# Down weights kept on the chip, gate/up weights in pieces of half the size, and the smaller edits that make room for it

## The chip, the cores and the metric

The program runs on the 8 cores of one Trainium2 chip; every core runs the same instructions on its own eighth of the rows, and no core waits for another. The metric is the device time in microseconds (us) of the slowest core, median of several runs; lower is better.

Names of the engines, as in the rows: PE is TensorE (matmuls; PEld its weight loads), DVE is VectorE, ACT is ScalarE, POOL is GpSimd, SP is SyncE, which here only issues DMAs.

## The reference, cut to what matters

`x` holds 2 sequences of 16384 rows of 1024 float32 values; the scan runs along a sequence:

```
xn = (x - mean(x)) / sqrt(var(x) + 1e-5)
# recurrent branch
gu = gamma * (xn @ W_in.T + b_in)
h_t = exp(lambda_log) * h_(t-1) + gu_t            # scan along the rows
s = h @ W_out.T + b_out + xn
# gated feed-forward branch, int weights times 1/127
hid = silu(xn @ w_gate.T / 127) * (xn @ w_up.T / 127)      # 3072 wide
g = silu(hid @ w_down.T / 127)
out = x + s * g
```

## The kernel before, in words

A core has 4096 rows in 8 tiles of 512 (`NT`, `T`), and ahead of them tile 0, a warm-up of 256 rows that only fills the state of the scan. `W_in` and `W_out` are loaded once and stay in SBUF as bf16. The order on each engine is written out by hand: a recorder (`Sched`) notes each engine's instructions and waits, and a wait names a mark, that is, one earlier instruction of another engine. Five stages follow each other on PE in every tile `k`:

- T: 32 transposes (L245), 4 for each of the 8 blocks of 128 columns of the normalized rows `xnb`, into 4 PSUM banks in turn. ACT (L364) and DVE (L418) take turns to copy the banks to `xnbT`; the second four blocks wait for the copies of the first four.
- U: 64 matmuls with `winT` (L264), 8 per bank, two banks in turn, each evicted by ACT (L379) to `guT`.
- gate/up: 24 chunks `c` of 128 hidden columns, each 8 matmuls for gate (L287) and 8 for up (L295). ACT makes the silu (L390), DVE the product with up into `hbT` (L458); the scan of the recurrent branch (L425) lies between these on DVE.
- S: 8 blocks `b` (4 row groups `m` by 2 halves `n`). A block begins with a matmul with one row of weights that puts the bias `b_out` into the bank (L310), then 8 matmuls with `woutT` (L315). DVE adds the normalized rows from `xnb` (float32) and writes `s_sb` (L471). Block `b` waits for the eviction of block `b - 2`.
- D: 192 matmuls with the down weights `wdfull` (L333), row groups in the order 1, 0, 2, 3. ACT makes the silu (L348), POOL the product with `s_sb` (L527), the sum with `x` (L531) and the store of a row group (L542).

While D runs, DVE (L185 and after) and ACT (L226) normalize the next tile into `xnb`.

Three streams of DMAs matter here. SP loads the gate/up weights, 6 MB per tile in pieces of two chunks (1 MB, L504), into two buffers in turn; piece `G` waits for the last matmul that read piece `G - 2`. POOL loads the down weights, also 6 MB per tile in 4 DMAs (L513), as soon as the last D matmul of the tile before is done; then it does the second half of that tile's products and sums, stores them, waits for the stores, and loads the rows of the tile after next (2 MB, L139). At the start SP also loads the small constants; PE's first transposes and DVE's `bgam` wait for all that count on the semaphore `s_sets` (L156).

Of the kernel before, what the change touches and what calls it, by code (L numbers as in the profile page):

```python
# [18 lines left out]
NT = 8  # L19
NK = D // 128  # L20
NHC = H // 128
NGU = H // 256
WARM = 256
QINV = 1.0 / 127.0
NSETUP_G = 16 * 2
NSETUP_A = 16 * 3
NSETUP_S = 16 * 5
# [36 lines left out]
def build_nc():  # L64
# [11 lines left out]
    bout_h = di("bout", [1, D])  # L76
    mask_h = di("mask", [128, 1])
    ident_h = di("ident", [128, 128])
    ones_h = di("ones1", [1, 128], BF16)
# [7 lines left out]
    wgubuf = [sb(f"wgubuf{i}", [128, NK * 512], BF16) for i in range(2)]  # L87
    wdfull = sb("wdfull", [128, NHC * D], BF16)
    xbuf = [sb(f"xbuf{i}", [128, 4 * D], F32) for i in range(2)]
    xnb = sb("xnb", [128, 4 * D], F32)  # L90
# [18 lines left out]
    bout_sb = sb("bout_sb", [1, D], F32)  # L109
    bout_bf = sb("bout_bf", [1, D], BF16)  # L110
    mask_sb = sb("mask_sb", [128, 1], F32)
    ident_sb = sb("ident_sb", [128, 128], F32)
    ones_sb = sb("ones_sb", [1, 128], BF16)
# [9 lines left out]
    for s in ("s_x0", "s_x1", "s_out0", "s_out1", "s_wgu0", "s_wgu1",  # L123
              "s_wdf", "s_setg", "s_sets", "s_t", "s_v", "s_a", "s_g",
              "s_xh0", "s_xh1", "s_xh2", "s_seta"):
        sems[s] = ctx.enter_context(nc.semaphore(s))
# [3 lines left out]
    def walk():  # L130
# [23 lines left out]
        for src, dst in ((gam_h, gam_sb), (bin_h, bin_sb), (bout_h, bout_sb),  # L154
                         (mask_h, mask_sb), (ones_h, ones_sb)):
            O("sync", lambda eng, s=src, d=dst: eng.dma_start(d[:, :], s[:, :]),  # L156
              inc="s_sets", n=16)
# [75 lines left out]
        def tensor_tile(k):  # L233
# [5 lines left out]
            for kc in range(NK):  # L239
                if kc >= 4:  # L240
                    W("tensor", mark=("Tevac", k, kc - 4))
                elif k >= 2:
                    W("tensor", mark=("dsilu", k - 1, kc))
                for j in range(jw):
                    O("tensor", lambda eng, kc=kc, j=j: eng.transpose(  # L245
                        pb[kc % 4][:, j * 128:(j + 1) * 128],
                        xnb[:, j * D + kc * 128: j * D + kc * 128 + 128],
                        ident_sb[:, :]),
                        inc=None if j < jw - 1 else "s_t",
                        mark=None if j < jw - 1 else ("T", k, kc))  # L250
# [22 lines left out]
            for g in range(NGU):  # L273
                G = (k - 1) * NGU + g
                W("tensor", mark=("wgu", G))
                for cc in range(2):
                    c = 2 * g + cc
                    gb = 2 + 2 * (c % 2)
                    ub = 3 + 2 * (c % 2)
                    if c >= 2:  # L280
                        W("tensor", mark=("gsilu", k, c - 2))
                        W("tensor", mark=("gumul", k, c - 2))
                    elif k >= 2:
                        W("tensor", "s_a",
                          mark=("dsilu", k - 1, 3 if c == 0 else 5))
                    for kc in range(NK):
                        O("tensor", lambda eng, g=g, cc=cc, kc=kc, gb=gb: eng.matmul(  # L287
                            pb[gb][:, 0:512],
                            wgubuf[g % 2][:, kc * 512 + cc * 128: kc * 512 + cc * 128 + 128],
                            xnbT[:, kc * T:(kc + 1) * T],  # L290
                            start=(kc == 0), stop=(kc == NK - 1)),
                            inc=None if kc < NK - 1 else "s_t",
                            mark=None if kc < NK - 1 else ("gmm", k, c))
                    for kc in range(NK):
                        O("tensor", lambda eng, g=g, cc=cc, kc=kc, ub=ub: eng.matmul(  # L295
                            pb[ub][:, 0:512],
                            wgubuf[g % 2][:, kc * 512 + 256 + cc * 128: kc * 512 + 256 + cc * 128 + 128],
                            xnbT[:, kc * T:(kc + 1) * T],
                            start=(kc == 0), stop=(kc == NK - 1)),
                            inc=None if kc < NK - 1 else "s_t",  # L300
                            mark=None if kc < NK - 1 else ("umm", k, c))
# [4 lines left out]
            for b in range(8):  # L306
                m, n = b // 2, b % 2
                if b >= 2:
                    W("tensor", mark=("sevac", k, b - 2))
                O("tensor", lambda eng, b=b, n=n: eng.matmul(  # L310
                    pb[b % 2][:, 0:512], ones_sb[0:1, :],
                    bout_bf[0:1, n * 512:(n + 1) * 512],
                    start=True, stop=False))
                for kc in range(NK):
                    O("tensor", lambda eng, b=b, m=m, n=n, kc=kc: eng.matmul(  # L315
                        pb[b % 2][:, 0:512],
                        hTb[:, kc * T + m * 128: kc * T + m * 128 + 128],
                        woutT[:, kc * D + n * 512: kc * D + n * 512 + 512],
                        start=False, stop=(kc == NK - 1)),
                        inc=None if kc < NK - 1 else "s_t",  # L320
                        mark=None if kc < NK - 1 else ("S", k, b))
# [30 lines left out]
        def scalar_tile(k):  # L352
# [9 lines left out]
            for kc in range(0, NK, 2):  # L362
                W("scalar", mark=("T", k, kc))
                O("scalar", lambda eng, kc=kc, tw=tw: eng.copy(  # L364
                    xnbT[:, kc * T: kc * T + tw], pb[kc % 4][:, 0:tw]),
                    inc="s_a", mark=("Tevac", k, kc))
# [34 lines left out]
        def vector_tile(k):  # L401
# [14 lines left out]
            for kc in range(1, NK, 2):  # L416
                W("vector", mark=("T", k, kc))
                O("vector", lambda eng, kc=kc, tw=tw: eng.tensor_copy(  # L418
                    xnbT[:, kc * T: kc * T + tw], pb[kc % 4][:, 0:tw]),
                    inc="s_v", mark=("Tevac", k, kc))  # L420
# [47 lines left out]
            for b in range(8):  # L468
                m, n = b // 2, b % 2
                W("vector", mark=("S", k, b))  # L470
                O("vector", lambda eng, b=b, m=m, n=n: eng.tensor_tensor(  # L471
                    s_sb[:, m * D + n * 512: m * D + n * 512 + 512],
                    pb[b % 2][:, 0:512],
                    xnb[:, m * D + n * 512: m * D + n * 512 + 512], ALU.add),
                    inc="s_v", mark=("sevac", k, b))
# [17 lines left out]
        def sync_tile(k):  # L493
            if k == 0:
                return
            for g in range(NGU):
                G = (k - 1) * NGU + g
                if G >= 2:
                    k2, g2 = (G - 2) // NGU + 1, (G - 2) % NGU
                    W("sync", mark=("umm", k2, 2 * g2 + 1))  # L500
                src = wgu_t[:, g * 512:(g + 1) * 512].rearrange(
                    "(kc p) h -> p kc h", p=128)
                dst = wgubuf[G % 2][:, :].rearrange("p (kc h) -> p kc h", h=512)
                O("sync", lambda eng, s=src, d=dst: eng.dma_start(d, s),  # L504
                  inc=f"s_wgu{G % 2}", n=16, mark=("wgu", G))
# [10 lines left out]
        def gpsimd_tile(k):  # L516
# [7 lines left out]
            for b in ((2, 3, 0, 1, 4, 5, 6, 7) if k < NT else (2, 0, 4, 6)):  # L524
# [12 lines left out]
                if b % 2 == 1 or k == NT:  # L537
                    if k == NT:
                        W("gpsimd", mark=("comb", k, b + 1))
                    src = xbuf[p][:, m * D:(m + 1) * D]  # L540
                    dst = out_h[(k - 1) * T + m * 128: (k - 1) * T + m * 128 + 128, :]
                    O("gpsimd", lambda eng, s=src, d=dst: eng.dma_start(d, s),  # L542
                      inc=f"s_out{k % 2}", n=16,
                      mark=("store", k) if m == 3 else None)
                    if m == 0 and k < NT:
                        W("gpsimd", mark=("down_m", k, 3))
                        wd_load(k + 1)
# [8 lines left out]
        W("scalar", "s_sets", value=NSETUP_S)  # L556
        O("scalar", lambda eng: eng.copy(bout_bf[:, :], bout_sb[:, :]),
          inc="s_a", mark=("setupA",))
        DR("scalar")

        for k in range(NT + 1):
            tensor_tile(k)
            scalar_tile(k)
            vector_tile(k)
            sync_tile(k)
            gpsimd_tile(k)
        W("gpsimd", mark=("store", NT))
# [43 lines left out]
def make_in_maps(inputs):  # L611
# [16 lines left out]
            [np.ascontiguousarray(wg.T).reshape(D, NGU, 256),  # L628
             np.ascontiguousarray(wu.T).reshape(D, NGU, 256)],
# [36 lines left out]
```

How the kernel before makes its waits and increments, by code:

```python
    def play(eng, name):  # L575
        for item in sc.ops[name]:
            if item[0] == "op":
                _, make, inc, n = item
                ins = make(eng)
                if inc is not None:
                    ins.then_inc(sems[inc], n)
            else:
                _, sem, v = item
                eng.wait_ge(sems[sem], v)
```

## Time and profile before

| | |
|---|---|
| median of 3 runs | 1372.25 us (1368.17 to 1405.78) |
| span of the profiled execution, slowest core | 1370.4 us, 1.85 us under the median |
| spans of the 8 cores in it | 1355.9 to 1370.4 us |
| granted TensorE clock, mean of a core | 0.992 to 0.995 |
| PE busy | 1294.2 us, 94% of the span |
| DVE, ACT, POOL busy | 347.0, 289.9, 198.9 us |
| DMA | 190.90 MB, mean 139 GB/s |

The span runs from the first to the last instruction of the core; no other own time of that execution is given, so the difference of 1.85 us to the median is carried along as it is. A row of the chain of waits gives a start, a duration and what the end of the program depended on in that time. In a table of windows each row is a stretch with the busy time of each engine, the granted clock (1.00 is full) and the busy share of the 16 DMA engines. "<-" behind a group names what ended the idle time ahead of it.

### The profile page before, as it was taken

The page shows a single profiled execution, that of the slowest core. Times are in us where ns is not written, and L with a number is a line of the kernel's source. Part 1 is how long each engine was busy: PE and PEld are TensorE (multiplying, and loading weights), DVE is VectorE, ACT ScalarE, POOL GpSimd, SP SyncE. Part 2 cuts the span into 40 slices and gives each one's busy share as a digit, 9 for nine tenths or more (in the row PEclk, how much of TensorE's full clock was granted, in tenths as well). Part 3 has the DMA queues.
Part 4 walks back from the last instruction along what each step waited for, and adds up shares of the span by engine and source line. Part 5 has one row for each costly group of instructions (what it writes and reads, how often), then busy time and mean ns, then how long its engine had stood idle before and what let it go on. Part 6 is the DMA issues. An engine that isn't in the chain of part 4 may idle for free.

```text
span 1370.4 us, 15875 instructions; the slowest of 8 cores (1355.9 to 1370.4 us)
## 1 busy us (share of the span) xinstructions
PE 1294.2 (94%) x6032; PEld 588.9 (43%) x6032; DVE 347.0 (25%) x566; ACT 289.9 (21%) x437; POOL 198.9 (15%) x197
## 2 busy tenths in 40 slices
PE   0699999999998999989999899999999999999997
PEld 0444445444453445434454344544445444454443
DVE  1423321223112240123301233022320334012322
ACT  2521123110231112311222112221123110231100
POOL 0000021300312003210042001330031300331002
PEclk9999999999999999999999999999999999999999
DMA  9954405753067410865127640366306652065301
GB/s 209 249 159 154 123 16 176 220 173 93 31 215 219 150 62 31 261 200 153 32 62 248 203 150 14 112 229 213 123 19 189 220 160 90 31 220 178 124 1 62
DMA packets 124782, 190.90 MB, mean 139 GB/s; under 512 B 3491, under 2 KB 101923, under 8 KB 124708
## 3 DMA queue, kind: packets, MB, share of 16 engines
q1 hardware_dynamic: 101524, 103.90, 24.5%
q0 software_dynamic: 23184, 85.99, 20.2%
q8 instruction: 50, 0.82, 0.2%
q14 instruction: 24, 0.20, 0.1%
HBM read 177.29 MB, written 16.78 MB: 142 GB/s over the span
## 4 chain that ended last, share of the span: by engine, by line
PE 87%; DMA 10%; issue 1%; DVE 1%; ACT 0%; SPq 0%; ACTq 0%; DVEq 0%; POOL 0%; POOLq 0%
PE pb L333 24%; PE pb L287 21%; PE pb L295 21%; PE pb L315 9%; PE pb L264 9%; DMA wgubuf<-wgu_t 8%; PE pb L245 2%; DMA ones_sb<-ones 2%; PE pb L310 1%; DVE stats L185 0%; ACT xnb L226 0%; SPq L156 0%; ACT guT L379 0%; DVE xbuf L486 0%; ACT L230 0%
## 5 line engine op out<-in xcount | busy, mean ns | idle before, releaser
L287 PE MATMUL pb<-xnbT,wgubuf 128*128 128x512 bf16 x1536 | 367.0, 383 | 24.9 <-DMA wgubuf<-wgu_t 23.1
L295 PE MATMUL pb<-xnbT,wgubuf 128*128 128x512 bf16 x1536 | 363.7, 380 | 0.0
L333 PE MATMUL pb<-wdfull,hbT 128*128 128x512 bf16 x1536 | 332.8, 379 | 0.0
L458 DVE SCALAR_TENSOR_TENSOR hbT<-pb,siluT 128x512 bf16<-128x512 f32 x192 | 132.8, 692 | 597.7 <-PE pb L295 597.7
L287 PEld LDWEIGHTS pb<-xnbT,wgubuf 128*128 128x128 bf16 x1536 | 149.0, 98 | 214.4 <-issue 41.1
L390 ACT ACTIVATE siluT<-pb 128x512 bf16<-128x512 f32 x192 | 114.6, 597 | 567.3 <-PE pb L287 561.1
L295 PEld LDWEIGHTS pb<-xnbT,wgubuf 128*128 128x128 bf16 x1536 | 150.5, 98 | 182.8 <-issue 2.6
L333 PEld LDWEIGHTS pb<-wdfull,hbT 128*128 128x128 bf16 x1536 | 150.1, 98 | 181.4
L527 POOL TENSOR_TENSOR gslab<-gslab,s_sb 128x512 bf16<-128x512 bf16 x60 | 70.9, 1181 | 812.5 <-ACT gslab L348 805.4
L264 PE MATMUL pb<-xnbT,winT 128*128 128x512 bf16 (+1 forms) x576 | 122.1, 374 | 4.0 <-ACT guT L379 4.0
L315 PE MATMUL pb<-woutT,guT 128*128 128x512 bf16 x512 | 121.6, 381 | 0.0
L531 POOL TENSOR_TENSOR xbuf<-xbuf,gslab 128x512 f32<-128x512 f32 x60 | 74.8, 1247 | 180.0 <-issue 176.0
L264 PEld LDWEIGHTS pb<-xnbT,winT 128*128 128x128 bf16 x576 | 57.5, 100 | 65.4 <-issue 4.7
L418 DVE CAST xnbT<-pb 128x512 bf16<-128x512 f32 (+1 forms) x36 | 23.6, 662 | 242.9 <-PE pb L245 242.7
L425 DVE TENSOR_TENSOR_SCAN guT<-lam_sb,carry,guT 128x512 bf16<-128x512 f32 x64 | 82.7, 1292 | 0.0
L245 PE MATMUL pb<-ident_sb,xnb 128*128 128x128 f32 x272 | 33.8, 282 | 39.4 <-DMA ones_sb<-ones 32.5
L315 PEld LDWEIGHTS pb<-woutT,guT 128*128 128x128 bf16 x512 | 44.8, 98 | 59.9 <-issue 14.5
L379 ACT ACTIVATE guT<-pb,bgam_sb,gam_sb 128x512 bf16<-128x512 f32 (+1 forms) x72 | 54.4, 756 | 57.1 <-PE pb L264 57.1
L471 DVE TENSOR_TENSOR s_sb<-pb,xnb 128x512 bf16<-128x512 f32 x64 | 44.3, 692 | 87.5 <-PE pb L315 87.5
L348 ACT ACTIVATE gslab<-pb 128x512 bf16<-128x512 f32 x64 | 33.9, 601 | 91.4 <-PE pb L333 66.3
L210 ACT ACT_TABLE_LOAD x9 | 11.5, 1283 | 194.9 <-DVE mv L190 194.9
L364 ACT CAST xnbT<-pb 128x512 bf16<-128x512 f32 (+1 forms) x36 | 20.1, 561 | 149.9 <-PE pb L245 149.9
(29 smaller groups left out, 242.4 us busy)
## 6 DMA issues: line engine op xcount, KB each, us to landing
wgubuf<-wgu_t SPq DMA_DIRECT2D x96, 1024.0 KB, 5.8
wdfull<-wd_t POOLq DMA_DIRECT2D x32, 1536.0 KB, 18.7
out<-xbuf POOLq DMA_DIRECT2D x32, 512.0 KB, 3.0
xbuf<-xe POOLq DMA_DIRECT2D x7, 2048.0 KB, 13.1
winT<-win_t POOLq DMA_DIRECT2D x1, 2048.0 KB, 30.3
xbuf<-xe SPq DMA_DIRECT2D x1, 2048.0 KB, 26.0
woutT<-wout_t POOLq DMA_DIRECT2D x1, 2048.0 KB, 18.8
xbuf<-xe SPq DMA_DIRECT2D x2, 512.0 KB, 8.6
```

Of the source, the lines that this page charges most:

```text
L245: O("tensor", lambda eng, kc=kc, j=j: eng.transpose(pb[kc % 4][:, j * 128:(j + 1) * 128], xnb[:, j * D + kc * 128: j * D + kc * 128 + 128] ...
L264: O("tensor", lambda eng, ec=ec, kc=kc, tw=tw: eng.matmul(pb[ec % 2][:, 0:tw], winT[:, kc * D + ec * 128: kc * D + ec * 128 + 128], xnbT[: ...
L287: O("tensor", lambda eng, g=g, cc=cc, kc=kc, gb=gb: eng.matmul(pb[gb][:, 0:512], wgubuf[g % 2][:, kc * 512 + cc * 128: kc * 512 + cc * 128 ...
L295: O("tensor", lambda eng, g=g, cc=cc, kc=kc, ub=ub: eng.matmul(pb[ub][:, 0:512], wgubuf[g % 2][:, kc * 512 + 256 + cc * 128: kc * 512 + 25 ...
L315: O("tensor", lambda eng, b=b, m=m, n=n, kc=kc: eng.matmul(pb[b % 2][:, 0:512], hTb[:, kc * T + m * 128: kc * T + m * 128 + 128], woutT[:, ...
L333: O("tensor", lambda eng, c=c, m=m, n=n: eng.matmul(pb[2 * m + n][:, 0:512], hbT[:, c * T + m * 128: c * T + m * 128 + 128], wdfull[:, c * ...
L379: O("scalar", lambda eng, ec=ec, tw=tw: eng.activation(guT[:, ec * T: ec * T + tw], pb[ec % 2][:, 0:tw], AF.Identity, bias=bgam_sb[:, ec:e ...
L390: O("scalar", lambda eng, c=c: eng.activation(siluT[c % 2][:, :], pb[2 + 2 * (c % 2)][:, 0:512], AF.Silu, scale=QINV), inc="s_a", mark=("g ...
L425: eng.tensor_tensor_scan(hTb[:, ec * T: ec * T + tw], lam_sb[:, ec:ec + 1].broadcast_to([128, tw]), guT[:, ec * T: ec * T + tw], init, ALU ...
L458: O("vector", lambda eng, c=c: eng.scalar_tensor_tensor(hbT[:, c * T:(c + 1) * T], pb[3 + 2 * (c % 2)][:, 0:512], QINV, siluT[c % 2][:, :] ...
L527: O("gpsimd", lambda eng, b=b, m=m, n=n: eng.tensor_mul(gslab[b % 4][:, :], gslab[b % 4][:, :], s_sb[:, m * D + n * 512: m * D + n * 512 + ...
L531: O("gpsimd", lambda eng, b=b, m=m, n=n, p=p: eng.tensor_add(xbuf[p][:, m * D + n * 512: m * D + n * 512 + 512], xbuf[p][:, m * D + n * 51 ...
```

## The change

- The down weights are loaded once, ahead of tile 1; the 4 loads per tile go, and with them POOL's wait for the last D matmul.
- A gate/up piece is one chunk (128 columns of gate and 128 of up, 512 KB), in four buffers (`NWB`) of half the size; piece `G` waits for the matmuls of piece `G - 4`. A row of a piece is 512 bytes in DRAM where it was 1024.
- `xnb` and the identity become bf16, so the transposes and the copies behind them read and write bf16.
- The bias matmul (L310) goes. `b_out` is loaded as 128 rows of 1024 floats (512 KB where it was 4 KB), and DVE makes `x * rstd + b_out` for each row group in float32 (`resid`, two buffers) ahead of the two evictions that add it and `-mean * rstd`.
- The last instructions wait for one more store, of the tile before the last.

```
-wgubuf = [sb(f"wgubuf{i}", [128, NK * 512], BF16) for i in range(2)]
+wgubuf = [sb(f"wgubuf{i}", [128, NK * 256], BF16) for i in range(NWB)]
-xnb = sb("xnb", [128, 4 * D], F32)
+xnb = sb("xnb", [128, 4 * D], BF16)
+resid = [sb(f"resid{i}", [128, D], F32) for i in range(2)]
...
-                O("tensor", lambda eng, b=b, n=n: eng.matmul(
-                    pb[b % 2][:, 0:512], ones_sb[0:1, :],
-                    bout_bf[0:1, n * 512:(n + 1) * 512],
-                    start=True, stop=False))
...
-            W("tensor", mark=("wdload", k))
+            W("tensor", mark=("wdload", 1))
...
+                if n == 0:
+                    O("vector", lambda eng, m=m, p=k % 2: eng.scalar_tensor_tensor(
+                        resid[m % 2][:, :], xbuf[p][:, m * D:(m + 1) * D],
+                        rstd4[:, m:m + 1], bout_sb[:, :], ALU.mult, ALU.add))
+                    DR("vector")
                 W("vector", mark=("S", k, b))
-                O("vector", lambda eng, b=b, m=m, n=n: eng.tensor_tensor(
+                O("vector", lambda eng, b=b, m=m, n=n: eng.scalar_tensor_tensor(
                     s_sb[:, m * D + n * 512: m * D + n * 512 + 512],
-                    pb[b % 2][:, 0:512],
-                    xnb[:, m * D + n * 512: m * D + n * 512 + 512], ALU.add),
+                    pb[b % 2][:, 0:512], negmr4[:, m:m + 1],
+                    resid[m % 2][:, n * 512: n * 512 + 512], ALU.add, ALU.add),
...
-                if G >= 2:
-                    k2, g2 = (G - 2) // NGU + 1, (G - 2) % NGU
-                    W("sync", mark=("umm", k2, 2 * g2 + 1))
+                if G >= NWB:
+                    k2, c2 = (G - NWB) // NHC + 1, (G - NWB) % NHC
+                    W("sync", mark=("umm", k2, c2))
...
-                    if m == 0 and k < NT:
-                        W("gpsimd", mark=("down_m", k, 3))
-                        wd_load(k + 1)
```

On DVE, around stage S of tile 1, there stand before (L471 are the evictions, L185 the statistics of the next tile):

```order
L458 SCALAR_TENSOR_TENSOR hbT<-pb,siluT 128x512
L435 CAST carry<-guT 128x1 x8
L471 TENSOR_TENSOR s_sb<-pb,xnb 128x512 x8
L185 BN_STATS stats<-xbuf 128x6 x8
L190 BN_AGGR mv<-stats 128x2 x4
```

and now, with L465 the new `resid` and L470 the evictions:

```order
L452 SCALAR_TENSOR_TENSOR hbT<-pb,siluT 128x512
L429 CAST carry<-guT 128x1 x8
L465 SCALAR_TENSOR_TENSOR resid<-xbuf,rstd,bout_sb 128x1024
L470 SCALAR_TENSOR_TENSOR s_sb<-pb,negmr,resid 128x512 x2
L465 SCALAR_TENSOR_TENSOR resid<-xbuf,rstd,bout_sb 128x1024
L470 SCALAR_TENSOR_TENSOR s_sb<-pb,negmr,resid 128x512 x2
```

Four instructions of 1024 columns have come in, one ahead of each pair of evictions; PE's third block waits for the first eviction, and so for the first of them.

On POOL, at the end of tile 1, there stand before (gslab are the gates, xbuf1 the rows of tile 1):

```order
L531 TENSOR_TENSOR xbuf1<-xbuf1,gslab1 128x512
L542 DMA out<-xbuf1 128x1024
L513 DMA wdfull<-wd_t 128x6x1024 x4
L527 TENSOR_TENSOR gslab0<-gslab0,s_sb 128x512
L531 TENSOR_TENSOR xbuf1<-xbuf1,gslab0 128x512
L527 TENSOR_TENSOR gslab1<-gslab1,s_sb 128x512
```

and now:

```order
L530 TENSOR_TENSOR xbuf1<-xbuf1,gslab1 128x512
L541 DMA out<-xbuf1 128x1024
L526 TENSOR_TENSOR gslab0<-gslab0,s_sb 128x512
L530 TENSOR_TENSOR xbuf1<-xbuf1,gslab0 128x512
L526 TENSOR_TENSOR gslab1<-gslab1,s_sb 128x512
```

The four loads of down weights are gone from the middle of a tile's products and sums, which move up.

On SP, at the start, there stand before:

```order
L139 DMA xbuf<-xe 128x4x1024
L156 DMA gam_sb<-gam 128x8
L156 DMA bin_sb<-bin 128x8
L156 DMA bout_sb<-bout 1x1024
L156 DMA mask_sb<-mask 128x1
L156 DMA ones_sb<-ones 1x128
L504 DMA wgubuf<-wgu_t 128x8x512 x96
```

and now:

```order
L137 DMA xbuf<-xe 128x4x1024
L154 DMA gam_sb<-gam 128x8
L154 DMA bin_sb<-bin 128x8
L154 DMA bout_sb<-bout 128x1024
L154 DMA mask_sb<-mask 128x1
L503 DMA wgubuf<-wgu_t 128x8x256 x192
```

The load of `ones` is gone, that of `bout` has 128 rows in place of one and stands among the constants that the first transposes wait for, and the weights come in twice as many pieces.

## Rows read from the trace of the kernel before

**Rows 1.** Page, its head.
```profile
span 1370.4 us, 15875 instructions; the slowest of 8 cores (1355.9 to 1370.4 us)
```

**Rows 2.** Windows from one tile's first transpose to the next: tiles 1, 2, 4, all eight.
```profile
57.24:217.78 160.54, 159.79 (x746) 72.26 (x747) 41.99 (x76) 32.64 (x48) 10.44 (x10) 1.00 0.38 123
217.78:381.97 164.19, 161.05 (x746) 72.54 (x745) 40.75 (x66) 34.49 (x52) 25.94 (x25) 0.99 0.45 141
...
544.91:711.31 166.40, 161.31 (x746) 72.48 (x745) 40.63 (x66) 34.49 (x52) 26.81 (x25) 0.99 0.45 139
...
sum 1305.28, PE 1280.01 PEld 578.48 DVE 329.41 ACT 267.59 POOL 189.82; mean PE 160.00 PEld 72.31 DVE 41.18 ACT 33.45 POOL 23.73
```

**Rows 3.** Chain of waits in tile 2: start, duration, what.
```profile
217.78 3.49 PE pb L245 x32
221.27 13.81 PE pb L264 x64
...
255.94 6.92 DMA wgubuf<-wgu_t
...
263.21 1.89 PE pb L287 x8
...
270.35 9.34 DMA wgubuf<-wgu_t
...
280.04 3.04 PE pb L287 x8
...
323.33 0.32 PE pb L310
323.64 1.83 PE pb L315 x8
...
340.53 41.44 PE pb L333 x192
```

**Rows 4.** Windows of tile 2: gate/up, S, and 5 us after a wait.
```profile
235.10:323.30 88.20, 85.06 (x385) 37.52 (x383) 25.57 (x31) 15.11 (x25) 11.06 (x10) 0.98 0.62 193
323.30:340.50 17.20, 17.20 (x74) 6.48 (x74) 6.11 (x16) 0.00 (x0) 0.00 (x0) 1.00 0.20 62
...
280.00:285.00 5.00, 4.96 (x16) 1.96 (x17) 0.00 (x0) 0.60 (x1) 0.00 (x0) 0.66 0.44 155
```

**Rows 5.** Timeline of stage T in tile 3: start, duration, instruction, idle before.
```profile
381.81 3.66 PE L245 MATMUL pb<-ident_sb,xnb 128*128 128x128 f32 x32
382.50 0.58 ACT L364 CAST xnbT<-pb 128x512 bf16<-128x512 f32 x1 [20.01 <-PE pb L245]
...
383.82 0.69 DVE L418 CAST xnbT<-pb 128x512 bf16<-128x512 f32 x1 [0.18 <-PE pb L245]
```

**Rows 6.** Groups by form: DVE instructions of 512 columns.
```profile
L471 DVE TENSOR_TENSOR s_sb<-pb,xnb 128x512 bf16<-128x512 f32 x64 | 44.3, 692 | 87.5 <-PE pb L315 87.5
...
L486 DVE TENSOR_TENSOR xbuf<-xbuf,gslab 128x512 f32<-128x512 f32 x4 | 6.3, 1575 | 0.3
```

**Rows 7.** DMA queues and issues: KB each, median us to landing.
```profile
q1 hardware_dynamic: 101524, 103.90, 24.5%
...
wgubuf<-wgu_t SPq DMA_DIRECT2D x96, 1024.0 KB, 5.8
wdfull<-wd_t POOLq DMA_DIRECT2D x32, 1536.0 KB, 18.7
```

**Rows 8.** Timeline of POOL in tile 2.
```profile
218.39 3.32 POOL L513 DMA_DIRECT2D wdfull<-wd_t  x4 [12.08 <-PE pb L245]
...
243.49 1.51 POOL L531 TENSOR_TENSOR xbuf<-xbuf,gslab 128x512 f32<-128x512 f32 x1 [20.18 <-issue]
...
265.98 0.75 POOL L139 DMA_DIRECT2D xbuf<-xe  x1 [7.93 <-DMA out<-xbuf]
```

**Rows 9.** Timeline of the start: DVE behind the last small load.
```profile
32.36 0.17 DVE L406 TENSOR_TENSOR bgam_sb<-bin_sb,gam_sb 128x8 f32<-128x8 f32 x1 [12.51 <-DMA ones_sb<-ones]
32.74 4.84 DVE L185 BATCH_NORM_STATS2 stats<-xbuf 128x6 f32<-128x512 f32 x8 [0.21 <-issue]
```

More of the change, by code:

```diff
@@ L21 @@
 NHC = H // 128
-NGU = H // 256
 WARM = 256
+NWB = 4
 QINV = 1.0 / 127.0
@@ L26 @@
 NSETUP_A = 16 * 3
-NSETUP_S = 16 * 5
+NSETUP_S = 16 * 4
 class Sched:
@@ L75, in build_nc @@
     bin_h = di("bin", [128, NK])
-    bout_h = di("bout", [1, D])
+    bout_h = di("bout", [128, D])
     mask_h = di("mask", [128, 1])
-    ident_h = di("ident", [128, 128])
-    ones_h = di("ones1", [1, 128], BF16)
+    ident_h = di("ident", [128, 128], BF16)
     out_h = nc.dram_tensor("out", [NT * T, D], F32, kind="ExternalOutput").ap()
@@ L108, in build_nc @@
     bgam_sb = sb("bgam_sb", [128, NK], F32)
-    bout_sb = sb("bout_sb", [1, D], F32)
-    bout_bf = sb("bout_bf", [1, D], BF16)
+    bout_sb = sb("bout_sb", [128, D], F32)
     mask_sb = sb("mask_sb", [128, 1], F32)
-    ident_sb = sb("ident_sb", [128, 128], F32)
-    ones_sb = sb("ones_sb", [1, 128], BF16)
+    ident_sb = sb("ident_sb", [128, 128], BF16)
     eps_h = di_eps = nc.dram_tensor("epsv", [128, 1], F32,
@@ L124, in build_nc @@
               "s_wdf", "s_setg", "s_sets", "s_t", "s_v", "s_a", "s_g",
-              "s_xh0", "s_xh1", "s_xh2", "s_seta"):
+              "s_xh0", "s_xh1", "s_xh2", "s_seta", "s_wgu2", "s_wgu3", "s_win"):
         sems[s] = ctx.enter_context(nc.semaphore(s))
@@ L154, in walk @@
         for src, dst in ((gam_h, gam_sb), (bin_h, bin_sb), (bout_h, bout_sb),
-                         (mask_h, mask_sb), (ones_h, ones_sb)):
+                         (mask_h, mask_sb)):
             O("sync", lambda eng, s=src, d=dst: eng.dma_start(d[:, :], s[:, :]),
@@ L245, in tensor_tile @@
                     O("tensor", lambda eng, kc=kc, j=j: eng.transpose(
-                        pb[kc % 4][:, j * 128:(j + 1) * 128],
+                        pb[kc % 4][:, :].bitcast(BF16)[:, j * 128:(j + 1) * 128],
                         xnb[:, j * D + kc * 128: j * D + kc * 128 + 128],
@@ L272, in tensor_tile @@
                 return
-            for g in range(NGU):
-                G = (k - 1) * NGU + g
+            for c in range(NHC):
+                G = (k - 1) * NHC + c
                 W("tensor", mark=("wgu", G))
[L276 to L301, printed above, removed]
@@ new lines, in tensor_tile @@
+                gb = 2 + 2 * (c % 2)
+                ub = 3 + 2 * (c % 2)
+                if c >= 2:
+                    W("tensor", mark=("gsilu", k, c - 2))
+                    W("tensor", mark=("gumul", k, c - 2))
+                elif k >= 2:
+                    W("tensor", "s_a",
+                      mark=("dsilu", k - 1, 3 if c == 0 else 5))
+                for kc in range(NK):
+                    O("tensor", lambda eng, G=G, kc=kc, gb=gb: eng.matmul(
+                        pb[gb][:, 0:512],
+                        wgubuf[G % NWB][:, kc * 256: kc * 256 + 128],
+                        xnbT[:, kc * T:(kc + 1) * T],
+                        start=(kc == 0), stop=(kc == NK - 1)),
+                        inc=None if kc < NK - 1 else "s_t",
+                        mark=None if kc < NK - 1 else ("gmm", k, c))
@@ L302, in tensor_tile @@
+                for kc in range(NK):
+                    O("tensor", lambda eng, G=G, kc=kc, ub=ub: eng.matmul(
+                        pb[ub][:, 0:512],
+                        wgubuf[G % NWB][:, kc * 256 + 128: kc * 256 + 256],
+                        xnbT[:, kc * T:(kc + 1) * T],
+                        start=(kc == 0), stop=(kc == NK - 1)),
+                        inc=None if kc < NK - 1 else "s_t",
+                        mark=None if kc < NK - 1 else ("umm", k, c))
             if k == 1:
@@ L318, in tensor_tile @@
                         woutT[:, kc * D + n * 512: kc * D + n * 512 + 512],
-                        start=False, stop=(kc == NK - 1)),
+                        start=(kc == 0), stop=(kc == NK - 1)),
                         inc=None if kc < NK - 1 else "s_t",
@@ L364, in scalar_tile @@
                 O("scalar", lambda eng, kc=kc, tw=tw: eng.copy(
-                    xnbT[:, kc * T: kc * T + tw], pb[kc % 4][:, 0:tw]),
+                    xnbT[:, kc * T: kc * T + tw],
+                    pb[kc % 4][:, :].bitcast(BF16)[:, 0:tw]),
                     inc="s_a", mark=("Tevac", k, kc))
@@ L418, in vector_tile @@
                 O("vector", lambda eng, kc=kc, tw=tw: eng.tensor_copy(
-                    xnbT[:, kc * T: kc * T + tw], pb[kc % 4][:, 0:tw]),
+                    xnbT[:, kc * T: kc * T + tw],
+                    pb[kc % 4][:, :].bitcast(BF16)[:, 0:tw]),
                     inc="s_v", mark=("Tevac", k, kc))
@@ L495, in sync_tile @@
                 return
-            for g in range(NGU):
-                G = (k - 1) * NGU + g
-                if G >= 2:
-                    k2, g2 = (G - 2) // NGU + 1, (G - 2) % NGU
-                    W("sync", mark=("umm", k2, 2 * g2 + 1))
-                src = wgu_t[:, g * 512:(g + 1) * 512].rearrange(
+            for c in range(NHC):
+                G = (k - 1) * NHC + c
+                if G >= NWB:
+                    k2, c2 = (G - NWB) // NHC + 1, (G - NWB) % NHC
+                    W("sync", mark=("umm", k2, c2))
+                src = wgu_t[:, c * 256:(c + 1) * 256].rearrange(
                     "(kc p) h -> p kc h", p=128)
-                dst = wgubuf[G % 2][:, :].rearrange("p (kc h) -> p kc h", h=512)
+                dst = wgubuf[G % NWB][:, :].rearrange("p (kc h) -> p kc h", h=256)
                 O("sync", lambda eng, s=src, d=dst: eng.dma_start(d, s),
-                  inc=f"s_wgu{G % 2}", n=16, mark=("wgu", G))
+                  inc=f"s_wgu{G % NWB}", n=16, mark=("wgu", G))
         def wd_load(k):
@@ L555, in walk @@
         O("scalar", lambda eng: eng.activation(lam_sb[:, :], ll_sb[:, :], AF.Exp))
-        W("scalar", "s_sets", value=NSETUP_S)
-        O("scalar", lambda eng: eng.copy(bout_bf[:, :], bout_sb[:, :]),
-          inc="s_a", mark=("setupA",))
         DR("scalar")
@@ L566, in walk @@
             gpsimd_tile(k)
+        W("gpsimd", mark=("store", NT - 1))
         W("gpsimd", mark=("store", NT))
@@ L627, in make_in_maps @@
         "wgu_t": np.ascontiguousarray(np.concatenate(
-            [np.ascontiguousarray(wg.T).reshape(D, NGU, 256),
-             np.ascontiguousarray(wu.T).reshape(D, NGU, 256)],
+            [np.ascontiguousarray(wg.T).reshape(D, NHC, 128),
+             np.ascontiguousarray(wu.T).reshape(D, NHC, 128)],
             axis=2).reshape(D, 2 * H)).astype(bf),
@@ L634, in make_in_maps @@
         "bin": np.ascontiguousarray(b_in.reshape(NK, 128).T),
-        "bout": np.ascontiguousarray(b_out.reshape(1, D)),
-        "ident": np.eye(128, dtype=np.float32),
-        "ones1": np.ones((1, 128), dtype=bf),
+        "bout": np.ascontiguousarray(np.broadcast_to(b_out.reshape(1, D), (128, D))),
+        "ident": np.eye(128, dtype=np.float32).astype(bf),
         "epsv": np.full((128, 1), 1e-5, dtype=np.float32),
```

## The prediction

> **What bounds the kernel now.** I read the page's head first, then the windows from tile to tile, then the chain of waits inside one tile. The span is 1370.4 us [rows 1]: 57.24 us before tile 1's first transpose, eight tiles of 1305.28 us together, and a tail of 7.9 us [rows 2]. PE sets the end. In tile 2 the stages follow each other on the chain without a hole: T 3.49, U 13.81, D 41.44 us [rows 3]. D is 192 matmuls of 512 columns, so one is 41.44/192 = 0.2158 us. By that price 24 x 16 gate/up matmuls are 82.9 us, but that stage takes 88.2 [rows 4]. A block of S is 0.32 + 1.83 = 2.15 us [rows 3], eight are 17.2, while a block of U, with the same eight wide matmuls, is 13.81/8 = 1.73. A tile without waits is 3.49 + 13.81 + 82.9 + 17.2 + 41.44 = 158.8 us and eight are 1270.7; the tiles take 1305.3, so 34.6 us are waits. Most are for gate/up weights: 6.92 and 9.34 us from the order of a piece to its landing, where one piece lasts only 2 x 3.45 = 6.9 us of matmuls [rows 3]. After the longer wait the granted clock fell to 0.66 over 5 us, between its levels of 1.2 and 2.4 GHz [rows 4], and eight matmuls took 3.04 in place of 1.89 us [rows 3].
>
> **The change part by part.**
>
> *Bias matmul out.* PE loses one matmul and the hole around it per block. If S then runs at U's pace, a tile gains 17.2 - 13.8 = 3.4 us, eight tiles 27.1. U shows that two banks with an eviction by another engine keep that pace [rows 3].
>
> *Its cover, DVE.* What PE did is now four instructions of 1024 columns per tile on DVE, and block 3 of S waits for the first eviction, which now stands behind the first of them. No row shows a float32 instruction of 1024 columns with two operands from SBUF. Lower bound: two evictions of 512, 2 x 0.692 = 1.38 us; upper bound: two of the float32 sums of the tail, 2 x 1.575 = 3.15 us [rows 6]. I take 1.38: in the tail POOL sums the other half of the same rows at the same time, and in S POOL is idle (0.00 busy) [rows 4]. Then the last product and the state copies (6.11 less seven evictions of 0.69, 1.3 us, done about 1.55 after S begins) [rows 4, 6], resid to 2.95, eviction to 3.65, against 3.45 when block 3 is due: 0.2 late, call it 0.3. Later groups need 1.38 + 2 x 0.69 = 2.8 of 3.45 us and are hidden. Loss 8 x 0.3 = 2.4 us.
> The Trainium skill (VectorE: DVE Perf Modes, on the TRN2 errata) gives a float32 tensor_tensor (N + 151) cycles at 0.96 GHz; for 512 that agrees with the 692 ns of the evictions, and for 1024 it makes an estimate of 1.22 us, by which the loss would be some 1 us in place of 2.4. The 1575 ns of the tail speak against it.
>
> *bf16 transposes.* By D's price 128 columns take 0.2158/4 = 0.054 us, so 32 are 1.73 us at best; at worst T stays at 3.49. In between stand the copies: ACT's first copy starts 0.69 us after the first transpose, 0.25 after its block of four; a DVE copy lasts 0.69 and the next begins 0.18 later [rows 5]. With blocks of 0.22 us DVE copies blocks 2 and 4 from 0.68 to 2.24, and block 8, which waits for the second of these, ends at 2.46. I take 2.5: gain 1.0 a tile, 8 us.
>
> *Down weights once, four smaller buffers.* The four loads of 1536 KB per tile go [rows 7]. They do not meet the waits directly. They hold POOL: after issuing them at 218.39 POOL's next sum starts only at 243.49 after 20.18 us idle, the rows of the tile after next are ordered at 265.98, and those 2 MB then run beside the piece that landed after 9.34 us [rows 3, 8]. Without the loads POOL's second half follows at once, and stores and rows move up into U and the first chunks. What is late next could be the same collision at an earlier place; there the buffers decide. A piece of half the size is ordered with three chunks in hand, 3 x 3.45 = 10.35 us, where before 6.9 were; the longest landing in tile 2 was 9.34 for twice the bytes. So the waits go. I leave 0.5 us a tile for waits of other kinds: gain 34.6 - 4 = 30.6 us.
> SP issues 192 DMAs in place of 96, but nothing else is queued on it. What POOL's dropped wait held back was only the second half of the same tile's sums. The wait for the last store but one stands behind work that is done by then. ACT writes `xnb` as bf16 under D, with no one waiting: nothing.
>
> *Start.* PE and DVE start behind the constants, whose last one landed at about 32.3 us; DVE's statistics of tile 1 stand right behind them, and ACT behind those [rows 9]. Now 512 KB more stand in that queue. Half of a 1 MB landing is 2.9 us [rows 7]; nothing if another load ends later anyway, 5.8 if it shares the engines with the weights being loaded. I take +2.9.
>
> Sum: -27.1 + 2.4 - 8 - 30.6 + 2.9 = -60.4. Span 1370.4 - 60.4 = 1310; with the 1.85 us by which the median stands above the profiled span, **1312 us**.
>
> **The rivals.**
>
> *The waits stay* (the change doesn't do what it says): if pieces wait for something other than depth and collisions, such as the service of all 8 cores' loads, the 30.6 us are not gained: 1312 + 31 = 1343. For it: the down loads, ordered from 218.39 and landing after 18.7 us at the median, were over before the waits came [rows 3, 7, 8]. Against it: landings of 5.8 us at the median need no more than half of the new 10.35 [rows 7].
>
> *DVE becomes the bound of S.* At 3.15 us per resid the first eviction ends at 1.55 + 3.15 + 0.69 = 5.4, 1.9 late, and each of three more groups needs 4.5 of 3.45, 3.2 more: 5.1 a tile, 41 in all, less the 2.4 counted: 1312 + 39 = 1351. Against it: POOL's idle in S [rows 4].
>
> *Packets of 512 bytes cost as much as packets of 1024, and a little more: slower than before.* The queue's 101524 packets took 24.5% of 16 engines [rows 1, 7]: 0.245 x 16 x 1370.4 / 101524 = 52.9 ns each. A piece has 1024 packets as before, 64 per engine: 3.39 us if a packet costs the same, 1.69 if bytes count. Twenty pieces are ordered inside the stage, the first at 3.45, the last needed at 23 x 3.45 = 79.4, so 76 us; take off 3 MB of rows and stores at 3.39 us per MB, and 3.3 us per piece are left. At 52.9 ns that is 0.09 x 20 = 2 us a tile (1326). It decides from 3.68 us per piece, 57.5 ns per packet: 7.6 us a tile eat the whole gain. At 64 ns, a fifth above the average, 4.1 us per piece lose 16 us a tile: 1440. Against it: two pieces carry the bytes of one, and all but a few of those packets were twice as long.
> The Trainium skill (DMA: Bandwidth & Descriptors, Rules for kernel authors) speaks against this change: it asks for at least 1 MiB per DMA. Its fit of 2.0 us plus bytes at 436 GB/s makes estimates of 4.4 us for 1 MB and 3.2 for 512 KB; the trace has 5.8 for the first and nothing for the second. By 3.2 us, even one piece after the other, the sum stays; it is a reason to keep this rival at all.
>
> **How the numbers follow.** Forecast 0.77, waits stay 0.11, DVE-bound 0.06, packets 0.06. Low end: T at 1.73, no loss in S, no waits left, no delay at the start: 6 + 2.4 + 4 + 2.9 = 15 less, 1297. High end: T unchanged +8, start +2.9, 1 us a tile in S +5.6, packets at equal cost +14: 1343, which takes in the case that the waits stay. Range 1297 to 1344. A measurement of this kernel can tell about 2% from no change, so faster is below 1344.8, slower above 1399.7: faster takes the forecast and two thirds of the waits that stay, 0.84; same the rest of those and the DVE case, 0.10; slower the packets, 0.06.
>
> **What would show it.** Windows of a tile near 155 us. On the chain: S blocks of 1.73 us, T at 2.5, no DMA of `wgubuf` between tiles 2 and 8. Pieces landing in about 4 us, well under 10. `resid` at 1.2 to 1.4 us and at most one short wait of PE in S. POOL's sums of the second half in U. Granted clock 1.00 in gate/up. First work of PE near 35 us. The prediction is wrong if pieces land later than 10 us, if S stays above 15 us, or if the clock falls in tiles without waits.

## The result and the profile after

The changed kernel takes 1323.2 us at the median; its ratio to the kernel before is 0.9647, 95% interval 0.9615 to 0.9678. It is faster, inside the range, and 11 us above the forecast. Some executions are longer because the cores of one die show a lower granted clock; ratios and their intervals leave these out, medians do not.

The page of the changed kernel: its head, the queue of the gate/up weights, and their landing.

```profile
span 1321.7 us, 16060 instructions; the slowest of 8 cores (1307.9 to 1321.7 us)
...
q1 hardware_dynamic: 201504, 104.39, 28.3%
...
wgubuf<-wgu_t SPq DMA_DIRECT2D x192, 512.0 KB, 3.8
```

The span is 48.7 us shorter than in [rows 1]. Windows from tile to tile (1, 2, 4, 8 and the sum), then the five stages of tile 2 in the order T, U, gate/up, S, D; columns as in [rows 2]:

```profile
55.92:211.81 155.89, 154.21 (x737) 70.64 (x737) 46.18 (x81) 32.55 (x48) 10.45 (x10) 1.00 0.43 130
211.81:369.85 158.04, 154.41 (x738) 70.63 (x736) 44.78 (x70) 34.31 (x52) 21.59 (x21) 1.00 0.37 107
...
526.93:686.32 159.39, 156.10 (x738) 71.03 (x737) 44.78 (x70) 34.30 (x52) 21.59 (x21) 0.99 0.38 106
...
1158.20:1313.60 155.40, 154.41 (x737) 70.59 (x735) 46.87 (x62) 27.80 (x46) 19.09 (x19) 1.00 0.28 85
sum 1257.68, PE 1236.80 PEld 565.27 DVE 361.73 ACT 266.14 POOL 159.06; mean PE 154.60 PEld 70.66 DVE 45.22 ACT 33.27 POOL 19.88
...
211.81:214.33 2.52, 2.15 (x34) 1.84 (x32) 1.38 (x4) 1.91 (x4) 0.00 (x0) 1.00 0.00 0
214.33:228.14 13.81, 13.81 (x65) 6.33 (x65) 0.31 (x1) 7.53 (x12) 9.83 (x9) 1.00 0.10 40
228.14:313.85 85.71, 83.04 (x386) 37.51 (x385) 25.44 (x31) 15.11 (x25) 1.35 (x2) 1.00 0.60 172
313.85:328.41 14.56, 13.97 (x66) 6.19 (x64) 11.29 (x20) 0.00 (x0) 0.00 (x0) 1.00 0.14 39
328.41:369.85 41.44, 41.44 (x194) 18.77 (x192) 6.36 (x15) 9.76 (x12) 10.41 (x10) 1.00 0.06 26
```

Eight tiles take 1257.68 us where they took 1305.28 [rows 2]. T fell from 3.49 to 2.52, S from 17.20 to 14.56, U and D stand; gate/up fell from 88.2 to 85.71 in tile 2 [rows 3, 4], but not to 82.9. Tiles 1 and 8 show what lies between: they take 155.9 and 155.4 us, against 157 to 159 in the others. These two are the tiles in which no load of rows is ordered: POOL orders the rows of tile `k + 2` in tile `k + 1`, for `k` from 1 to 6. Those of tile 2 were ordered ahead of tile 1, at 34.08 us, and landed 46.0 us later, early in its gate/up stage.

The chain of waits in tile 2 shows the wait that is left. A piece was ordered at 235.30 and landed 12.58 us later.

```profile
235.30 12.58 DMA wgubuf<-wgu_t
247.88 0.35 issue
248.23 1.89 PE pb L283 x8
```

POOL's timeline there shows what was ordered ahead of it:

```profile
228.60 0.59 POOL L541 DMA_DIRECT2D out<-xbuf  x1 [0.57 <-issue]
232.30 0.75 POOL L137 DMA_DIRECT2D xbuf<-xe  x1 [3.10 <-DMA out<-xbuf]
```

And the DMA queues of the changed kernel in the window from 236 to 242 us (packets, MB, share of the 16 engines) show who was served:

```profile
q0 software_dynamic: 393, 1.61, 84.1%
q1 hardware_dynamic: 105, 0.05, 3.9%
```

POOL's sums, stores and the load of the next rows did move up, as predicted, from 265.98 [rows 8] to 232.30 in a tile that begins 6 us sooner. But from 236 to 242 us POOL's queue, that of the rows, had 84.1% of the engines and the weights 3.9%.

The view of waits adds up PE's idle time ahead of the gate matmuls, in us, with the number of waits and the longest:

```profile
PE pb L283 <- DMA wgubuf<-wgu_t: 7.7, 4, 2.7
PE pb L283 <- DVE guT L419: 4.6, 2, 2.3
```

The two that it puts down to DVE's scan are of the same kind: in the kernel with late rows below, neither line is left. Most of the rest is slower matmuls behind a wait: in tile 4 the granted clock is 0.99, and PE is busy 1.7 us longer than in tile 2.

### The profile page after: what moved, and what is told of

It is laid out like the page before. It is cut to its first block, busy times and chain, and to the rows that moved or that the text cites. A ratio compares the mean times of both kernels' runs of the same rounds, so it can differ in the third digit from the quotient of the medians.

```text
span 1321.7 us, 16060 instructions; the slowest of 8 cores (1307.9 to 1321.7 us)
## 1 busy us (share of the span) xinstructions
PE 1249.6 (95%) x5968; PEld 574.4 (43%) x5968; DVE 378.9 (29%) x598; ACT 287.3 (22%) x436; POOL 168.1 (13%) x169
## 3 DMA queue, kind: packets, MB, share of 16 engines
q1 hardware_dynamic: 201504, 104.39, 28.3%
## 4 chain that ended last, share of the span: by engine, by line
PE 88%; DMA 6%; DVE 3%; issue 1%; ACT 1%; SPq 0%; DVEq 0%; ACTq 0%; POOL 0%; POOLq 0%
PE pb L325 25%; PE pb L283 24%; PE pb L291 24%; PE pb L262 9%; PE pb L307 6%; DMA wgubuf<-wgu_t 4%; DMA mask_sb<-mask 2%; PE pb L243 1%; DVE resid L465 1%; DVE s_sb L470 0%; DVE hbT L452 0%; DVE carry L429 0%; ACT xnbT L356 0%; DVE stats L183 0%; DVE guT L419 0%
## 5 line engine op out<-in xcount | busy, mean ns | idle before, releaser
L307 PE MATMUL pb<-woutT,guT 128*128 128x512 bf16 x512 | 113.1, 379 | 4.9 <-DVE s_sb L470 4.9
L411 DVE COPY xnbT<-pb 128x512 bf16<-128x512 bf16 (+1 forms) x36 | 14.4, 408 | 237.9 <-PE pb L243 237.0
L307 PEld LDWEIGHTS pb<-woutT,guT 128*128 128x128 bf16 x512 | 49.5, 98 | 67.2 <-issue 8.6
L530 POOL TENSOR_TENSOR xbuf<-xbuf,gslab 128x512 f32<-128x512 f32 x60 | 69.2, 1153 | 29.4 <-issue 25.4
L243 PE MATMUL pb<-ident_sb,xnb 128*128 128x128 bf16 x272 | 19.5, 224 | 41.8 <-DMA mask_sb<-mask 32.0
L470 DVE SCALAR_TENSOR_TENSOR s_sb<-pb,negmr,resid 128x512 bf16<-128x512 f32 x64 | 47.3, 749 | 23.9 <-PE pb L307 20.4
L208 ACT ACT_TABLE_LOAD x9 | 11.5, 1283 | 184.4 <-DVE mv L188 184.4
L356 ACT COPY xnbT<-pb 128x512 bf16<-128x512 bf16 (+1 forms) x36 | 18.6, 563 | 141.9 <-PE pb L243 140.8
```

The source lines that it names most:

```text
L307: O("tensor", lambda eng, b=b, m=m, n=n, kc=kc: eng.matmul(pb[b % 2][:, 0:512], hTb[:, kc * T + m * 128: kc * T + m * 128 + 128], woutT[:, ...
L470: O("vector", lambda eng, b=b, m=m, n=n: eng.scalar_tensor_tensor(s_sb[:, m * D + n * 512: m * D + n * 512 + 512], pb[b % 2][:, 0:512], ne ...
L530: O("gpsimd", lambda eng, b=b, m=m, n=n, p=p: eng.tensor_add(xbuf[p][:, m * D + n * 512: m * D + n * 512 + 512], xbuf[p][:, m * D + n * 51 ...
```

## The experiments

**Who makes the waits.** Theory A: the load of the rows stops the weights' queue for as long as it runs. Six kernels take apart the two edits of the change that bear on it, and move the rows out of the way.

Down weights once, alone, on the kernel before:

```
-            W("tensor", mark=("wdload", k))
+            W("tensor", mark=("wdload", 1))
-                    if m == 0 and k < NT:
-                        W("gpsimd", mark=("down_m", k, 3))
-                        wd_load(k + 1)
```

> The kernel before with one edit: the down weights are loaded once; the gate/up pieces stay at 1 MB in two buffers, bias matmul and float32 transposes stay. Theory A (the 2 MB of the next rows, loaded by POOL, stop the gate/up queue for as long as they run, and a piece that is due then is late by what its buffers do not cover): the rows move up to the first chunks but still fall on the stage, and two buffers cover only 6.9 us, so tiles 2 to 7 still wait 3 to 5 us each; tiles 1 and 8, which have no such load beside them, wait for nothing; 1372 less 5 to 12, about 1364 us. Theory B (the waits of before came from the down loads themselves and from what they held back): all of the 34 us go, about 1340 us.

Measured: 1378.37 us, ratio 1.0044 (1.002 to 1.0067), if anything slower. POOL's timeline in its tile 2:

```profile
238.95 0.75 POOL L139 DMA_DIRECT2D xbuf<-xe  x1 [2.96 <-DMA out<-xbuf]
```

The chain of waits of the same kernel there:

```profile
242.02 11.24 DMA wgubuf<-wgu_t
253.26 0.35 issue
253.61 3.57 PE pb L287 x8
```

The rows are ordered 27 us sooner than in [rows 8], and the piece ordered behind them lands after 11.24 us. Theory B is out: without the down loads the waits stand, as one longer wait per tile, behind which eight matmuls take 3.57 us, more than the 3.04 of [rows 3]. Theory A had the place right and the sign wrong: it expected 1364. PE stood idle ahead of the gate matmuls for 22.9 us, in 7 waits, where it did so for 23.1 us in 17 before; but it was busy for 1299.6 us in place of 1294.2. What was lost shows as slower matmuls behind longer waits: the granted clock was 0.54, near its lower level of 1.2 GHz, in the 5 us behind this one, where [rows 4] has 0.66.

Pieces of half the size, alone, on the kernel before:

```
-wgubuf = [sb(f"wgubuf{i}", [128, NK * 512], BF16) for i in range(2)]
+wgubuf = [sb(f"wgubuf{i}", [128, NK * 256], BF16) for i in range(NWB)]
-                if G >= 2: ...   W("sync", mark=("umm", k2, 2 * g2 + 1))
+                if G >= NWB: ... W("sync", mark=("umm", k2, c2))
```

> The kernel before with one edit: gate/up pieces of 512 KB in four buffers; the down weights are loaded every tile as before. Theory A: the depth is what shortens the waits; the load of the next rows still falls on the stage, and with 10.35 us in hand in place of 6.9 about 2 us are left in tiles 2 to 7, as in the changed kernel; 1372 less about 20, 1352 us. Theory B: the waits come from the down loads, so the waits stay at about 4 us a tile and the time within 8 us of before, about 1366 us. If packets of 512 bytes were dear, slower than before.

Measured: 1360.43 us, ratio 0.9892 (0.9846 to 0.9937). POOL's timeline in its tile 2:

```profile
265.28 0.75 POOL L139 DMA_DIRECT2D xbuf<-xe  x1 [5.85 <-DMA out<-xbuf]
```

And the chain of waits of this kernel:

```profile
267.55 12.83 DMA wgubuf<-wgu_t
```

The place of the wait moved with the rows again, and half the bytes took 12.83 us. By the ratio some 15 us went (9 to 21 by its interval), which fits the 20 of theory A and not the 6 to 8 of theory B. Depth helps, but 10.35 us in hand are less than 12.83.

The changed kernel with the rows moved:

```
                 W("gpsimd", mark=("store", k))
+                W("gpsimd", mark=("umm", k + 1, 20))
                 x_load(k + 2)
```

> The changed kernel with one edit: the load of the rows of the tile after next waits until the up matmuls of chunk 20 are done, when all pieces of the tile have been ordered. Theory A: gate/up takes 82.9 us in every tile, with no wait for a piece; the 15 us of tiles 2 to 7 go, span about 1307 us, median about 1308. Rival C (the stores, or the first pieces after the pause, make the wait): the wait early in the stage stays and the time stays at 1323 us. In both the rows land some 12 us after their order and ahead of stage D, so nothing else waits.

Measured: 1310.53 us, ratio 0.9532 (0.9502 to 0.9562), 12.7 us under the changed kernel. POOL's timeline in its tile 2:

```profile
304.39 0.76 POOL L137 DMA_DIRECT2D xbuf<-xe  x1 [72.32 <-PE pb L291]
```

The windows of its tiles 2 to 4:

```profile
214.76:369.97 155.21, 153.35 (x723) 70.75 (x736) 44.80 (x70) 34.32 (x52) 21.62 (x21) 1.00 0.37 109
369.97:525.19 155.22, 153.31 (x723) 70.70 (x737) 44.79 (x70) 34.32 (x52) 21.64 (x21) 1.00 0.38 109
525.19:680.40 155.21, 153.35 (x724) 70.70 (x737) 44.79 (x70) 34.32 (x52) 21.63 (x21) 1.00 0.38 109
```

Each of them takes the 155.2 us of a tile without a wait. On all 8 cores tiles 2 to 7 take 931.4 us together, where those of the changed kernel take 933.7 to 946.4. The stores stand where they stood, so rival C is out.

With the rows out of the way, the two edits were undone one at a time. Down weights loaded in every tile again:

```
-            W("tensor", mark=("wdload", 1))
+            W("tensor", mark=("wdload", k))
+                    if m == 0 and k < NT:
+                        W("gpsimd", mark=("down_m", k, 3))
+                        wd_load(k + 1)
```

> The changed kernel with the late load of the rows, and the down weights loaded again in every tile, in the place on POOL where they stood before. If only the load of the rows can stop the gate/up queue for long enough: the down loads run beside U and the first chunks, covered by the four buffers, G stays at 82.9 us and the time at 1310 to 1313 us, so that loading them once is worth nothing by itself. If the down loads stop the queue as well: waits of some us at the start of G in tiles 2 to 8, 1325 us or more.

Measured: 1309.09 us, ratio 0.9551 (0.9523 to 0.9578; the runs of before beside it were 0.5 us faster than beside the one above). No wait for a piece is on its chain, although a piece now lands after 5.7 us at the median, not 3.9, and POOL again stands still behind the down loads, as its timeline shows:

```profile
239.33 1.16 POOL L530 TENSOR_TENSOR xbuf<-xbuf,gslab 128x512 f32<-128x512 f32 x1 [21.46 <-issue]
```

The landing of the pieces, from the page of the same kernel:

```profile
wgubuf<-wgu_t SPq DMA_DIRECT2D x192, 512.0 KB, 5.7
```

And 1 MB pieces in two buffers again (the diff of the pieces above, the other way round):

> The changed kernel with the late load of the rows, and the gate/up weights again in 1 MB pieces through two buffers. If the smaller pieces only helped to bridge the load of the rows: with that out of the way 1 MB lands in 5.3 us inside 6.9, G is 83 us and the time 1310 to 1313 us. If the stores of the tile before, or the depth itself, still matter: waits of 1 us or more a tile, 1320 us or more.

Measured: 1311.56 us, ratio 0.9568 (0.9541 to 0.9594). Its waits for weights in the whole program:

```profile
PE pb L285 <- DMA wgubuf<-wgu_t: 1.0, 2, 0.6
```

So neither half of the change's name is worth more than 1 us once the rows come at another time and the other half stands. The same one line on the kernel before, which has neither half:

> The kernel before with one edit: the rows of the tile after next are loaded behind chunk 20. If the load of the rows is the cause of the waits for weights there too: G falls from 87.2 us on average to about 83.5 in tiles 2 to 8, and the time from 1372 to some 1345 us, although down weights are loaded in every tile and pieces are 1 MB in two buffers. If the down loads and POOL's hold behind them are a cause of their own, half or more of the waits stay: 1358 us or more.

Measured: 1350.04 us, ratio 0.9836 (0.978 to 0.9891). The interval takes in the 1345 us of the first expectation (0.981) and just leaves out the 1358 of the second (0.990). The windows of tiles 2 to 4 on its slowest core:

```profile
218.08:377.77 159.69, 158.11 (x731) 72.42 (x745) 40.79 (x66) 34.51 (x52) 25.77 (x25) 1.00 0.46 145
377.77:536.96 159.19, 158.14 (x732) 72.39 (x745) 40.61 (x66) 34.52 (x52) 25.55 (x25) 1.00 0.46 146
536.96:701.30 164.34, 160.04 (x730) 72.75 (x744) 40.70 (x66) 34.50 (x52) 26.27 (x25) 0.99 0.44 141
```

And a part of the chain of waits in its tile 4:

```profile
568.32 9.51 DMA wgubuf<-wgu_t
577.83 0.35 issue
578.18 3.15 PE pb L287 x8
```

Tiles 2 and 3 are near the 158.8 us without waits, but single pieces of 1 MB are still late: 9.51 us in tile 4, with no rows beside them. On this core tiles 2 to 7 take 967.5 us, on the other seven 954.9 to 956.7, which is 2 to 4 us above six times 158.8; in the kernel before they took 973.4 to 983.4. So the rows make most of the waits there too, and the one slow core sets the time. What held its piece in tile 4 is not settled. The stores of the tile before ran then, and POOL's queue had 47.4% of the engines from 568 to 571 us and the weights 4.9%, but no run separates them here.

**The hole in S.** The first two `resid` instructions go into the gate/up stage (`resid_emit` is the instruction with its drain):

```
+                if c in (20, 21):
+                    resid_emit(c - 20)
...
-                if n == 0:
+                if n == 0 and m >= 2:
```

> The changed kernel with one edit: the first two of DVE's four resid instructions of a tile are made in the gate/up stage, behind the products of chunks 20 and 21. If the one hole of S is the first eviction standing behind the first resid: S falls from 14.56 to 13.8 us a tile, 8 x 0.75 = 6 us, about 1317 us. If instead the longer eviction (749 ns where it was 692) or the bank order bounds S, it stays at 14.5 and the time at 1323 us.

Measured: 1320.0 us, ratio 0.9604 (0.9576 to 0.9632). The 3 us to the changed kernel are inside the noise of the waits that both still have, so the stage decides. In the changed kernel's timeline at the start of S in tile 1, PE stands 0.66 us behind the first eviction; with the edit, below it, the matmuls of S run through.

```profile
157.68 1.28 DVE L465 SCALAR_TENSOR_TENSOR resid<-xbuf,rstd,bout_sb 128x1024 f32<-128x1024 f32 x1 [0.24 <-issue]
159.12 1.41 DVE L470 SCALAR_TENSOR_TENSOR s_sb<-pb,negmr,resid 128x512 bf16<-128x512 f32 x2 [0.15 <-issue]
160.01 10.52 PE L307 MATMUL pb<-woutT,guT 128*128 128x512 bf16 x48 [0.66 <-DVE s_sb L470]
```

The timeline of the kernel with the edit, at the same place:

```profile
156.62 13.98 PE L307 MATMUL pb<-woutT,guT 128*128 128x512 bf16 x62
...
158.74 0.75 DVE L475 SCALAR_TENSOR_TENSOR s_sb<-pb,negmr,resid 128x512 bf16<-128x512 f32 x1 [0.17 <-PE pb L307]
```

From its start to that of D (170.44) S now takes 13.8 us. The hole was the place of the first `resid`; the evictions of 0.75 us do not bound S.

**All of it.** Rows late, `resid` early, and at the start:

```
-        W("tensor", "s_sets", value=NSETUP_S)
...
                 lnchain(0)
+                lnchain(1)
                 W("vector", "s_sets", value=NSETUP_S)
                 ...
-                lnchain(1)
```

> The changed kernel with three edits: the rows of the tile after next loaded behind chunk 20; the first two resid instructions made in gate/up; and at the start PE's first transposes no longer wait for the constants on s_sets, and DVE makes the statistics of tile 1 ahead of its wait for them. The first two together: 1310.5 less 8 x 0.75 = 1304.5 us. The third: if the start hangs on those constants (the last lands near 32 us, the rows of tile 1 near 28.5), DVE begins its statistics 3 us earlier and all behind it moves: 1301.5 us. If it hangs on the load of the input weights or on ACT's work, the start stays at about 56 us and the time at 1304.5.

Measured: 1300.57 us, ratio 0.9485 (0.9452 to 0.9518), the fastest. The windows of its tiles 2 to 4:

```profile
210.68:365.14 154.46, 154.09 (x737) 70.77 (x736) 44.78 (x70) 34.32 (x52) 21.58 (x21) 1.00 0.38 110
365.14:519.61 154.47, 154.10 (x738) 70.78 (x737) 44.78 (x70) 34.30 (x52) 21.58 (x21) 1.00 0.37 109
519.61:674.07 154.46, 154.09 (x737) 70.77 (x736) 44.80 (x70) 34.32 (x52) 21.59 (x21) 1.00 0.37 109
```

DVE's timeline at its start:

```profile
30.93 4.84 DVE L182 BATCH_NORM_STATS2 stats<-xbuf 128x6 f32<-128x512 f32 x8 [10.76 <-DMA xbuf<-xe]
```

A tile is 2.52 + 13.81 + 82.88 + 13.81 + 41.44 us and nothing else. The third edit moved the start. On the core shown DVE waited for the rows of tile 1 until 30.93, in place of the constants until 32.3. On the 8 cores tile 1 began at 50.97 to 55.62 us, where it began at 55.10 to 57.47 in the changed kernel and at 56.02 to 58.02 in that with late rows. The core whose rows came last, the one shown, began at 55.62 and sets the time, so the time gained less than most cores did.

## Why the prediction was right, and which of its steps failed

- *PE sets the end, and a tile falls to near 155 us*: right. Five stages in a row, 157 on average where 155 was forecast.
- *bf16 transposes, T at 2.5*: right, 2.52. The copies went otherwise than assumed: a DVE copy from a bf16 bank took 423 ns, not 692, but ACT's stayed at 587, and the second blocks wait for ACT's too, so T came out the same. The groups by form of the changed kernel, which the next point reads too:

```profile
L465 DVE SCALAR_TENSOR_TENSOR resid<-xbuf,rstd,bout_sb 128x1024 f32<-128x1024 f32 x32 | 40.9, 1277 | 1.4 <-issue 1.4
...
L356 ACT COPY xnbT<-pb 128x512 bf16<-128x512 bf16 x32 | 17.3, 587 | 141.2 <-PE pb L243 140.1
...
L411 DVE COPY xnbT<-pb 128x512 bf16<-128x512 bf16 x32 | 13.4, 423 | 237.4 <-PE pb L243 236.6 <-issue 0.2
```

- *Bias out, DVE in*: the mechanism was right, the size of the hole off. A `resid` took 1.277 us, below the 1.38 taken; the rival at 3.15 did not come. But drains and hand-overs that the sum left out, and an eviction of 0.75 in place of 0.69, made the hole 0.75 us a tile and not 0.3: 8 x 2.64 = 21 us gained where 27.1 - 2.4 = 24.7 were forecast. The experiment with the early `resid` shows the place.
- *The waits go*: this step failed, by 12 us. Eight tiles less their five stages, 1257.68 - 8 x 155.2, leave 16 us of waits where 4 were forecast; 18 to 19 us were gained and not 30.6. The prediction said: "the longest landing in tile 2 was 9.34 for twice the bytes. So the waits go." It read a landing as the price of the piece's bytes. The runs show that it was mostly the time until the rows were through: 12.58, 11.24 and 12.83 us for pieces of 512 KB, 1 MB and 512 KB, each ordered 2 to 3 us behind the rows. The prediction named that collision, and that it could come back at an earlier place, and then let a depth of 10.35 us decide. What it should have set against that depth stood in the page of the kernel before, in the landing of the rows:

```profile
xbuf<-xe POOLq DMA_DIRECT2D x7, 2048.0 KB, 13.1
```

The same row in the page of the changed kernel:

```profile
xbuf<-xe POOLq DMA_DIRECT2D x7, 2048.0 KB, 12.6
```

By one of the prediction's own signs, pieces that land later than 10 us, this part was wrong. The rival that the waits stay was right for about half of them.
- *Packets of 512 bytes*: 0.283 x 16 x 1321.7 / 201504 = 29.7 ns each where those of 1024 took 52.9, a little over half; bytes count, and the rival is out. The Trainium skill (DMA: Bandwidth & Descriptors, Rules for kernel authors) asks for at least 1 MiB per DMA where the goal is the greatest bandwidth. Staying under it cost nothing here: 1 MB pieces in place of 512 KB changed the time by 1 us. A piece of 512 KB landed in 3.8 us, above the estimate of 3.2 from the fit that the same page of the Trainium skill gives; it gives that fit for DMAs issued by GpSimd, and these are issued by SP.
- *The start*, +2.9: it did not come. On the slowest cores the start moved by -1.3, and the 8 cores of one execution differ by 2 to 4 us there. The last constant landed at 31.8 us with 512 KB more ahead of it, not later than before [rows 9], in the changed kernel's chain of waits:

```profile
6.39 25.40 DMA mask_sb<-mask
```

The 4 KB of `gam`, ordered ahead of `b_out`, landed after 24.1 us and the 512 KB of `b_out` after 23.8, so their own bytes do not show. Why is open; no experiment took the bytes away.

The misses add up: 12.1 in gate/up and 3.6 in S, less 4.2 at the start, are 11.5 of the 11.7 us between the forecast span of 1310 and the measured one. That the start's miss went the other way was luck, and the range was wide enough to hold the case that all waits stay. What the two edits that give the change its name are worth was not forecast: of 48.7 us, some 29 come from the bias and the transposes, 18.5 from fewer waits and the rest from the start. On the kernel before, the smaller pieces alone brought some 15 us, the down weights alone nothing, and the one line that moves the rows some 22.

## What to carry to other kernels

Here a piece's time from order to landing was mostly the time of what ran ahead of it. Before trusting a deeper buffer, compare what it has in hand with the landing of the largest transfer that can be ordered beside it (10.35 us against 12 to 13), not with the landing of a smaller piece. Where two streams collide, look first whether one of them is due much later: here the rows are needed a whole stage after they were loaded, and on the kernel before, moving their order brought some 22 us, while removing nearly a quarter of all traffic (190.90 to 146.86 MB) brought none. A helper instruction that only needs old data belongs ahead of the stage in which a wait stands behind it.

## What the runs showed of the hardware that was not expected

- A load of 2 MB on POOL's queue took nearly all of the DMA engines from SP's queue, on which pieces were ordered: 84.1% against 3.9% from 236 to 242 us in the changed kernel, and 89.5% against 8.5% from 270 to 276 us in the kernel before.
- DVE's `tensor_copy` took 512 columns from PSUM to bf16 in 423 ns where the source was bf16 and in 692 where it was float32; ACT showed no such difference (587 and 585 ns).
- An eviction on DVE that adds a per-partition operand as well took 749 ns where the plain sum took 692 [rows 6].
